# The end of a graph attention layer: the first four heads' weights turned ahead of the last four heads' scores, their result finished on GpSimd, and the last features copied by VectorE

### Which function is being tuned?

```python
def _L1_gnn_ref(h, src, dst, W, attn_l, attn_r, W_res):
    hv = h.reshape(n, H, DIN)                      # n = 128, H = 12, DIN = 64
    ft = jnp.einsum('nhd,od->nho', hv, W)
    a1 = jnp.sum(ft * attn_l, axis=-1)
    a2 = jnp.sum(ft * attn_r, axis=-1)
    e = jax.nn.leaky_relu(a1[src] + a2[dst], negative_slope=NEG_SLOPE)
    m = jax.ops.segment_max(e, dst, num_segments=n)
    w = jnp.exp(e - m[dst])
    denom = jax.ops.segment_sum(w, dst, num_segments=n)
    alpha = w / jnp.maximum(denom[dst], 1e-16)
    agg = jax.ops.segment_sum(alpha[:, :, None] * ft[src], dst, num_segments=n)
    res = jnp.einsum('nhd,od->nho', hv, W_res)
    return jax.nn.relu((agg + res).reshape(n, H * DOUT))

x = x + _L0_gnn_ref(...)
h = jnp.maximum(_layernorm(x, axis=-1), 0.0)
x = x + _L1_gnn_ref(h, src, dst, ...)
```

### Which lines change?

The helper for scores is split into features and scores. TensorE's new order is: features and scores of the first three parts, features of the last part, transposes of heads 0 to 3, scores of the last part (heads 8 to 11), gather of heads 0 to 3, their residuals, and the rest as before. VectorE, and no longer ScalarE, copies the last part's features and scales heads 0 to 3, and it adds their residual ahead of the weighing of the other heads. GpSimd takes the positive part of this first third and adds the layer's input, in two instructions.

```diff
@@ -228,12 +228,13 @@
         xn_ready, x1_ready = sem("xn_ready"), sem("x1_ready")
         a_psum, a_ready = sem("a_psum"), sem("a_ready")
         h_first, h_rest = sem("h_first"), sem("h_rest")
-        res_psum, ft_ready, ft_last = sem("res_psum"), sem("ft_ready"), sem("ft_last")
+        res_psum, ft_ready = sem("res_psum"), sem("ft_ready")
         scaled, rden_ready = sem("scaled"), sem("rden_ready")
         z_psum, slope_ready, nzm_ready, w_ready = sem("z_psum"), sem("slope_ready"), sem("nzm_ready"), sem("w_ready")
         wT_psum, wT_ready = sem("wT_psum"), sem("wT_ready")
         gagg_psum = sem("gagg_psum")
-        y_ready, stored = sem("y_ready"), sem("stored")
+        y_ready = [sem(f"y_ready{g}") for g in range(NG)]
+        stored, summed, kept = sem("stored"), sem("summed"), sem("kept")
 
         def edge_rows(i):
 
@@ -305,7 +306,7 @@
                 sp.wait_ge(lo_ready, 2 * (GROUPS - SLOTS + i) + 2)
             sp.dma_start(wo_sb[:], wo).then_inc(in_wo, 16)
             for g in range(NG):
-                sp.wait_ge(y_ready, g + 1)
+                sp.wait_ge(y_ready[g], 1)
                 cs = slice(g * ZG * DH1, (g + 1) * ZG * DH1)
                 sp.dma_start(out[:, cs], y[:, cs]).then_inc(stored, 16)
             sp.wait_ge(stored, 16 * NG)
@@ -333,6 +334,12 @@
             nc.gpsimd.memset(vz[:], 0.0).then_inc(vz_zero, 1)
             pool.wait_ge(lo_ready, JOBS)
             nc.gpsimd.memset(ft[:, :, DH1:DH1 + 1], 1.0).then_inc(ft_ones, 1)
+
+            first = slice(0, ZG * DH1)
+            pool.wait_ge(summed, 1)
+            nc.gpsimd.tensor_scalar(y[:, first], y[:, first], 0.0, None, ALU.max).then_inc(kept, 1)
+            pool.wait_ge(kept, 1)
+            nc.gpsimd.tensor_tensor(y[:, first], y[:, first], x1[:, first], ALU.add).then_inc(y_ready[0], 1)
 
 
         @block.tensor
@@ -628,7 +635,7 @@
                 pe.matmul(bank3(bank, 2 * (b - a)), identb[:], mask[:].unsqueeze(1).to_broadcast([128, 2 * (b - a), 128]),
                           start=True, stop=False)
 
-            def gat_scores(part):
+            def gat_features(part):
 
                 a, b, bank = Z_PARTS[part]
                 for c in range(a, b):
@@ -636,6 +643,10 @@
                     mm = pe.matmul(banks[A_BANKS[part]][:, FW * (c - a):FW * (c - a + 1)], hT[:, c, :], w_ft[:, c, :],
                                    start=True, stop=True)
                 mm.then_inc(a_psum, 1)
+
+            def gat_scores(part):
+
+                a, b, bank = Z_PARTS[part]
                 for c in range(a, b):
                     for h in (2 * c, 2 * c + 1):
                         mm = pe.matmul(bank3(bank, ZG)[:, h - 2 * a, :],
@@ -660,8 +671,6 @@
                 edge_mask(part)
             xhat_turn(1 + L)
             pe.wait_ge(wbd_ready, 4)
-            for part in range(4):
-                gat_scores(part)
 
             def turn_weights(part):
 
@@ -677,7 +686,7 @@
 
                 a, b, _, bank = W_PARTS[part]
                 pe.wait_ge(wT_ready, part + 1)
-                pe.wait_ge(*((ft_ready, part + 2) if part < 2 else (ft_last, 1)))
+                pe.wait_ge(ft_ready, min(part, 2) + 2)
                 pe.wait_ge(ft_ones, 1)
                 if part == 0:
                     pe.wait_ge(slope_ready, 3)
@@ -686,9 +695,14 @@
                                    start=True, stop=True)
                 mm.then_inc(gagg_psum, 1)
 
+            for part in range(3):
+                gat_features(part)
+                gat_scores(part)
+            gat_features(3)
             turn_weights(0)
+            gat_scores(3)
+            gather(0)
             residuals(0)
-            gather(0)
             turn_weights(1)
             turn_weights(2)
             residuals(1)
@@ -901,8 +915,6 @@
             exp_weights(2)
             exp_weights(3)
             exp_weights(4)
-            nc.scalar.copy(ft[:, 8:12, 0:DH1].rearrange("p (c h) o -> p c h o", c=2), features(3)).then_inc(ft_last, 1)
-            scale(0)
             scale(1)
             scale(2)
             scale(3)
@@ -1192,15 +1204,20 @@
                 dve.wait_ge(res_psum, i + 1)
                 return banks[bank][:, (a - 2 * first) * DH1:(b - 2 * first) * DH1]
 
+            def scale(part):
+                a, b = W_PARTS[part][0:2]
+                return V.tensor_tensor(y[:, a * DH1:b * DH1].rearrange("p (h o) -> p h o", h=b - a),
+                                       sums_of(part)[:, :, 0:DH1],
+                                       rden[:, a:b].unsqueeze(2).to_broadcast([128, b - a, DH1]), ALU.mult)
+
             def add_residual(g):
                 cs = slice(g * ZG * DH1, (g + 1) * ZG * DH1)
-                dve.wait_ge(scaled, g + 1 if g < 2 else 4)
-                link(V.tensor_tensor(y[:, cs], y[:, cs], residual(g * ZG, (g + 1) * ZG), ALU.add))
+                return V.tensor_tensor(y[:, cs], y[:, cs], residual(g * ZG, (g + 1) * ZG), ALU.add)
 
             def result(g):
                 cs = slice(g * ZG * DH1, (g + 1) * ZG * DH1)
                 V.scalar_tensor_tensor(out=y[:, cs], in0=y[:, cs], scalar=0.0,
-                                       in1=x1[:, cs], op0=ALU.max, op1=ALU.add).then_inc(y_ready, 1)
+                                       in1=x1[:, cs], op0=ALU.max, op1=ALU.add).then_inc(y_ready[g], 1)
 
             a_out(0)
             features_out(0)
@@ -1211,25 +1228,29 @@
             a_out(2)
             features_out(2)
             a_out(3)
+            features_out(3)
+            weigh(0)
             maxima(2)
-            weigh(0)
             maxima(3)
-            maxima(4)
             link(weight_sums(0))
             reciprocals(0, 4)
+            maxima(4)
+            dve.wait_ge(rden_ready, 1)
+            link(scale(0))
+            add_residual(0).then_inc(summed, 1)
             weigh(1)
             weigh(2)
             weigh(3)
-            add_residual(0)
             link(weight_sums(1))
             reciprocals(4, 8)
-            result(0)
             link(weight_sums(2))
             link(weight_sums(3))
             reciprocals(8, 12)
-            add_residual(1)
+            dve.wait_ge(scaled, 1)
+            link(add_residual(1))
             result(1)
-            add_residual(2)
+            dve.wait_ge(scaled, 3)
+            link(add_residual(2))
             result(2)
```

### Where does the old version spend its time?

How to read it: one execution, slowest core, us unless ns; L and a number is a source line. 1 busy time by engine, 2 the same in 40 slices (tenths; PEclk the granted TensorE clock), 3 DMA queues, 4 the chain that set the end, 5 groups by cost and what they waited for, 6 DMA issues and landing times.

```text
span 153.9 us, 2700 instructions
## 1 busy us (share of the span) xinstructions
PE 143.6 (93%) x1001; PEld 135.1 (88%) x1001; DVE 133.1 (87%) x231; ACT 109.6 (71%) x202; POOL 3.8 (2%) x16
## 2 busy tenths in 40 slices
PE   6979999999979999989999997999999999989980
PEld 6978999998959999959999995999999999969870
DVE  6986798999989999978999988999695997877584
ACT  3069523987687699869499659679679597638972
POOL 6000300000000000000000000000000000000000
PEclk9999999999999999999999999999999999999997
DMA  4999799999999999994788994087000000000002
GB/s 144 361 410 398 269 436 419 426 424 416 424 424 421 421 419 424 412 404 132 268 278 297 316 395 180 0 304 311 4 0 2 0 4 0 0 0 4 0 0 102
DMA packets 5858, 37.13 MB, mean 241 GB/s; under 512 B 1044, under 2 KB 1622, under 8 KB 2390
## 3 DMA queue, kind: packets, MB, share of 16 engines
q1 hardware_dynamic: 5625, 36.77, 60.7%
q10 hardware_dynamic: 221, 0.20, 0.4%
HBM read 36.52 MB, written 0.39 MB: 240 GB/s over the span
## 4 chain that ended last, share of the span: by engine, by line
PE 75%; DVE 14%; ACT 7%; issue 2%; ACTq 0%; DVEq 0%
PE bank L360 19%; PE bank L363 19%; PE bank L369 19%; DVE xhat L954 4%; PE bank L485 3%; ACT shared L880 2%; DVE stats L944 2%; DVE shared L932 2%; ACT shared L871 2%; PE bank L390 2%; PE bank L350 2%; PE bank L572 2%; PE bank L396 2%; DVE shared L963 2%; ACT ring L890 2%
## 5 line engine op out<-in xcount | busy, mean ns | idle before, releaser
L999 DVE TENSOR_TENSOR w_lo<-ring,w_hi 128x1152 fp32r<-128x1152 f32 x52 | 68.8, 1350 | 2.8 <-ACT w_hi L753 2.7
L753 ACT CAST w_hi<-ring 128x1152 fp32r<-128x1152 f32 x52 | 58.6, 1158 | 7.7 <-DMA ring<-wstream 3.8
L360 PE MATMUL bank<-w_hi,aggT_hi 128*128 128x384 f32 x90 | 21.4, 345 | 0.0
L363 PE MATMUL bank<-w_lo,aggT_hi 128*128 128x384 f32 x90 | 20.7, 338 | 0.0
L369 PE MATMUL bank<-w_hi,aggT_lo 128*128 128x384 f32 x90 | 20.5, 342 | 0.0
L360 PE MATMUL bank<-w_hi,nodesT_hi 128*128 128x384 f32 x78 | 19.6, 359 | 0.1
L363 PE MATMUL bank<-w_lo,nodesT_hi 128*128 128x384 f32 x78 | 17.9, 337 | 0.0
L369 PE MATMUL bank<-w_hi,nodesT_lo 128*128 128x384 f32 x78 | 17.8, 335 | 0.0
L363 PEld LDWEIGHTS bank<-w_lo,aggT_hi 128*128 128x128 f32 x90 | 16.0, 188 | 0.4 <-DVE w_lo L999 0.4
L360 PEld LDWEIGHTS bank<-w_hi,aggT_hi 128*128 128x128 f32 x90 | 15.7, 188 | 0.6 <-ACT aggT_hi L718 0.5
L369 PEld LDWEIGHTS bank<-w_hi,aggT_lo 128*128 128x128 f32 x90 | 15.6, 188 | 0.1
(11 more groups left out here) (136 smaller groups left out, 204.4 us busy)
## 6 DMA issues: line engine op xcount, KB each, us to landing
ring<-wstream SPq DMA_DIRECT2D x26, 1152.0 KB, 9.8
ring<-wo SPq DMA_DIRECT2D x1, 2304.0 KB, 8.6
shared<-ef SPq DMA_DIRECT2D x4, 512.0 KB, 6.7
we_sb<-we SPq DMA_DIRECT2D x1, 768.0 KB, 4.9
x_sb<-x SPq DMA_DIRECT2D x1, 384.0 KB, 4.9
out<-ring SPq DMA_DIRECT2D x3, 128.0 KB, 1.7
small<-small_in ACTq DMA_DIRECT2D x1, 161.0 KB, 3.7
brow<-bias_p SPq DMA_DIRECT2D x6, 6.0 KB
```

The lines of the kernel that those rows point to most:

```text
L360: pe.matmul(bank[:, 0:HF], his[i], w_hi[:, js, i, :], start=start and i == 0, stop=False)
L363: pe.matmul(bank[:, 0:HF], his[i], w_lo[:, js, i, :], start=False, stop=False)
L753: nc.scalar.copy(w_hi[:, j % JSLOTS, :, :], ring[:, g % SLOTS, part * JU:(part + 1) * JU, :]).then_inc(hi_ready, 1)
L999: V.tensor_tensor(w_lo[:, j % JSLOTS, :, :], ring[:, g % SLOTS, part * JU:(part + 1) * JU, :], w_hi[:, j % JSLOTS, :, :].bitcast(F32), ALU ...
```

### What were the times without the change?

| what | value |
|---|---|
| median of three runs | 155.72 us (155.69 to 155.77) |
| time of the profiled execution | 155.66 us |
| its span in the profile | 153.9 us |
| busy TensorE (matmul), VectorE, ScalarE, GpSimd | 143.6, 133.1, 109.6, 3.8 us |
| mean granted TensorE clock | 0.993 of full speed |

### Did it help?

About level: a run takes 0.43% more time than it did.

The changed kernel takes 156.41 us (median of four runs, 156.35 to 156.48) against 155.72 us before: slower by 0.69 us, a ratio of 1.0043 with a 95% interval of 1.0031 to 1.0054. Its profiled span is 154.7 us, before 153.9 us.

What follows compares the result with a forecast made beforehand. The prediction took the end to hang on a chain through ScalarE: 0.6 - 0.12 - 0.06, about 0.4 us later at the final scalings, with the rest staying. It predicted 156.08 us, between 155.60 and 156.40.

Steps and rivals of the forecast that it cites:

- The delay of the last slopes: ScalarE idles about 0.6 us before the slopes of heads 8 to 11, moving all later exponentials back by that.
- Two savings, 0.12 and 0.06 us: Subtracted from the 0.6 us delay: residual addition taken away before the denominator read (0.12), smaller queue on TensorE (0.06).
- The smaller queue on TensorE: On TensorE, a smaller queue was to save some 0.06 us before the final scalings start.
- ScalarE's relief becoming idle time: ScalarE loses a copy and four scalings, some 1.1 us, expected to become idle time awaiting heads 4 to 7's reciprocals.
- the first saving: Taking away the residual addition ahead of the denominator read at 148.59 saves only about 0.12 us.
- Quicker exponentials: On ScalarE, all eight run at the first four's quicker pace and win back 0.3 us, for about 155.8 us.
- GpSimd's finish: GpSimd's finish of the first third has about two microseconds of slack before the last store.

### Why was the prediction right in its direction and short in its size?

The forecast was slower, at 156.08 us with 156.40 us as the upper bound; the kernel took 156.41 us, on that bound. The direction and the mechanism of the delay hold; the size was about half, 0.36 us of 0.69.

**Main cause.** TensorE runs its list in order: it now stands idle 0.17 us for the first four heads' exponentials and transposes them before it computes the scores of heads 8 to 11. ScalarE then idles 0.68 us for those scores, and the exponentials behind them start 0.80 us later. With this order alone on the kernel before, the time was 156.51 us against 155.75, the whole loss. The tail, counted from the addition that forms the layer's input to VectorE's last result, was 0.76 us longer with it and 0.74 us longer in the changed kernel.

**The delay of the last slopes was put at 0.6 us.** It came to 0.79: the chain of waits of the kernel before has the slope after the first four at 143.54, not at 143.6,

```profile
143.54 0.04 ACT shared L871
```

and that of the changed kernel has it at 144.38, not at 144.2; 0.05 of the difference was there before the tail. The sum of transposes and scores left out the steps into TensorE (0.05 us) and out of it (0.08 us), counted 0.44 us for transposes that hold the scores up for 0.50 us (142.73 to 143.23), and rounded the older start up.

**Two savings, 0.12 and 0.06 us, were subtracted from the delay. This is the step that failed: they were taken on a path that does not set the end.** The forecast followed the reciprocals of heads 4 to 7 to the start of the final scalings. That start did come a little less late than the slopes, by 0.72 us (149.72 against 149.00), and the denominators that it needs were read 0.12 us sooner than in the kernel with the new order alone (149.31 against 149.43). But the last four scalings need the reciprocals of heads 8 to 11, which wait for the end of the last gather, and they follow them by 0.02 us in both kernels. Before:

```profile
149.67 0.18 DVE L1186 RECIPROCAL rden<-den 128x4 f32<-128x4 f32 x1
...
149.88 0.93 ACT L890 ACTIVATE ring<-bank,rden 128x64 f32<-128x64 f32 x4
```

After, these reciprocals start at 150.47 us and the last four scalings at 150.68, both 0.80 us later, 0.75 net of the 0.05. The smaller queue on TensorE did not reach the end either. The transposes of heads 4 to 7 came 0.75 us later (146.73 against 145.98), less than their exponentials (0.85), but the last transposes, which wait for later exponentials, came 0.82 us later: at 148.03 us, where the kernel before has

```profile
147.21 0.38 PE L673 MATMUL bank<-ident,shared 128*128 128x128 f32 x2
```

So 0.74 us reach the end of the tail, not 0.4. Of the 0.3 us that the sum was short, 0.19 lie in the delay and the rest in these savings.

**ScalarE's relief becoming idle time was right.** It waits 1.89 us ahead of its final scalings, before 0.90. With the copy of the last features alone moved off ScalarE, the kernel took 155.74 us against 155.75: VectorE then waited 0.20 us for the gather instead. There the residual addition came 0.17 us earlier and the denominators behind it at the same time, so in the kernel before even the first saving was not to be had.

**Quicker exponentials, named as the strongest way to a time that is not slower, did not come.** The eight took 2.44 us, before 2.47.

**What the prediction did not see: the moved work is just as costly without the late scores.** With TensorE's and VectorE's orders restored, and only the copy, the scaling, the addition and GpSimd's finish left of the change, the tail was still 0.75 us longer, because VectorE scales and adds (0.43 and 0.42 us) before it weighs heads 4 to 7, for which TensorE's last gathers wait. In the changed kernel this work fits ahead of VectorE's 0.59 us of idle time, which the late scores open. The costs do not add up; each alone makes the tail longer by about the same amount, and removing one uncovers the other. So the late scores are enough for the loss, and are what the changed kernel's chain of waits goes through, but undoing them alone does not remove it. With only the scores put back, the kernel still took 156.26 us: the weighing of heads 0 to 3, with its input not there yet, now stood in front of the maxima of heads 4 to 7 on VectorE, and on TensorE the first gather waited for it ahead of the residual product. These two orders were not tried by themselves, and which of them counts stays open.

**GpSimd's finish was rightly left out of the sum.** It ends at 148.58 us (147.85 + 0.73) and the first store is issued at 148.61, before at 149.30; the last store, which sets the end, was issued at 152.55, before at 151.75, and gained nothing from that.

### What carries over to other kernels?

When work for an early part is moved ahead of a later part on an in-order engine, count what the later part's consumers lose, here 0.8 us on ScalarE, before counting what the early part gains. A saving counts only if every input of the next step moves: here one set of reciprocals came 0.12 us earlier than with the late scores alone, the other did not, and the scalings ended no sooner. When undoing a suspected cause gives little back, run the rest of the change alone too; two paths can each be long enough to hide the other.

### What did the runs show of the hardware?

GpSimd took more time than VectorE for the same finish (the profile's times on GpSimd are rough): its timeline in the changed kernel has two instructions where VectorE needs one of 0.42 us for 256 columns.

```profile
146.92 0.85 POOL L340 TENSOR_SCALAR ring<-ring 128x256 f32<-128x256 f32 x1 [21.94 <-DVE ring L1215]
147.85 0.73 POOL L342 TENSOR_TENSOR ring<-ring 128x256 f32<-128x256 f32 x1
```

They run beside VectorE's three weighings, which took 1.45 us with GpSimd at work and the same 1.45 us in the kernel with the new order alone, where GpSimd is idle. The Trainium skill, page "SBUF — State Buffer", section "Who interferes with whom", states that a VectorE instruction with at most one input in SBUF, outside its two-port modes, does not contend with GpSimd; the weighing has one input in PSUM and one in SBUF, and the trace agrees (1.45 us both ways).

VectorE's queue is held up by its first instruction that lacks its input: with the scores put back, the maxima of heads 4 to 7 were taken at 144.53 us, before at 143.70, behind a weighing for which the engine stood idle 0.83 us. The Trainium skill, page "PSUM — Partial Sum Buffer", section "Engine vs sequencer instructions", calls the queues of VectorE, ScalarE and GpSimd strictly first in, first out; the trace agrees, as ScalarE then idled 0.51 us for those maxima.
